# Reordering the last third of a fused attention and MLP kernel: one block's softmax ahead of another's convolution activation

## The chip, the core and the metric

The kernel runs on one NeuronCore of one Trainium2 chip. The metric is the device time of one execution in microseconds (us), lower is better. The engines are TensorE (PE in the profile; PEld is its weight load), VectorE (DVE), ScalarE (ACT), GpSimd (POOL) and SyncE (SP), which issues the DMAs.

## The reference

The input is 32 images of 32 channels and 16x16 pixels, float32. Two blocks follow each other; only the parts that run in the changed stretch of the kernel are written out.

```python
# block 0 (attention over channels, then an MLP)
h = biasfree_ln(x);  out = elgca_attn(h) + x          # depthwise 3x3, 1x1 projections, softmax over 8x8
m = biasfree_ln(out)
h = gelu(conv1x1(m, fc1_w) + fc1_b)                   # 32 -> 128 channels
h = h + gelu(depthwise3x3(h, pos_w) + pos_b)          # "conv" below
X = out + conv1x1(h, fc2_w) + fc2_b                   # 128 -> 32 channels

# block 1 (attention over the 256 pixels of an image)
q, k, v = X^T Wq + bq, X^T Wk + bk, X^T Wv + bv       # 256 x 32 each
a = softmax(q k^T, axis=1)                            # over the queries, 256 x 256 per image
y = X + (a v)^T
```

## The kernel before, in words

Images lie four to a column of 256 pixels: the 128 partitions are G = 4 groups ("quadrants") of 32 channels, so the 32 images make 8 *slots* (slot s, 4 images each) and 4 *chunks* (chunk k = slots 2k and 2k+1). The whole kernel is one program without loops over data on the chip. Each engine has a list of steps that is written out by hand, executed strictly in that order, and ordered against the other engines by semaphores alone (`wait_ge` on a count, `then_inc` on completion). The chunks go through the second half in the order `PIXEL_ORDER = (0, 2, 1, 3)`, so the slots are taken in the order 0, 1, 4, 5, 2, 3, 6, 7 (`slot_turn`). Chunk 1's depthwise convolution runs on VectorE (`conv_steps`), the other three chunks' on TensorE (`ON_PE = (0, 2, 3)`).

What one slot of block 1 needs, and the names and lines of it:

- TensorE `fc2_hidden_slots` and `fc2_conv_slots` (L356, L364) produce the MLP's output of chunk 3 in PSUM; VectorE `finish_block_slot` (L876) makes `X` of it. The input of the second is `acc`, which ScalarE's `conv_act` (L661) writes: four Gelus, counted by `conv_gelu`, after TensorE's nine `conv_taps` (L339).
- TensorE `project` (L387) makes queries and keys, `values` (L409) the values. VectorE `queries`/`query_slot` (L871, L881) moves the queries to SBUF, ScalarE `key_slot` (L671) the keys (counted by `k_ready`), VectorE `values` (L892) the values.
- TensorE `scores` (L416) writes four images' 256x256 scores of a slot into four PSUM banks, LOW (0 to 3) or HIGH (4 to 7).
- VectorE `maxima` (L899) takes the maxima, one instruction for each image.
- ScalarE `pixel_exp` (L692) makes the exponentials and their sums, two instructions (`jt` 0 and 1) for each image, eight for a slot; each image counts `exp_done` up by one. The last slot uses `pixel_exp_by_tokens` (L679), which goes through the four images once for each `jt`.
- VectorE `scale_values` (L904, L906; for slot 7 `scale_values_by_tokens`, L885, L887) divides the values by the sums. TensorE `weighted_values` (L429) multiplies. VectorE `finish` (L911) adds `X`, and SyncE stores (L208 a chunk, L211 a slot).

PSUM has eight banks of 2 KB for each partition, all in use in this stretch, so many waits on `exp_done`, `conv_gelu` or `y_ready` only say that a bank has been read and may be written again.

## Time and profile before

| what | value |
|---|---|
| time, three runs | 126.93, 127.6, 134.14 us; median 127.6 |
| the profiled execution | 126.93 us, span 125.0 us from the first to the last instruction |
| outside its span | 1.93 us |
| TensorE / weight load | 104.6 us busy (84%) / 55.2 us (44%) |
| ScalarE | 86.9 us busy (70%) |
| VectorE | 77.1 us busy (62%) |
| mean granted TensorE clock | 0.986 of full speed |

An engine's busy time is its sum over the whole kernel. It doesn't say which engine holds the others up in a given stretch: for that the timeline of each engine is read, with the idle time ahead of an instruction and what ended it.

### The profile page before, as it was taken

To read this page: it belongs to the slowest core of one execution; us is meant where nothing else is said; L and a number is where in the kernel's file an instruction comes from. 1 tells how busy PE (TensorE), PEld (TensorE's weight loads), DVE (VectorE), ACT (ScalarE), POOL (GpSimd) and SP (SyncE) were. 2 spreads that over 40 slices of the span, in tenths; PEclk is the share of its full clock that TensorE was granted. 3 is DMA by queue.
4 is the path that set the end of the run, shared out by engine and by line. 5 is a ranking of instruction groups with operands and counts; after the bars stand their busy time and mean duration, and the time that the engine had idled before them with its cause. 6 is when DMAs were issued, how large, how long until landed. Compare 5 with 4: busy or idle time off the path is not lost.

```text
span 125.0 us, 5386 instructions
## 1 busy us (share of the span) xinstructions
PE 104.6 (84%) x2464; PEld 55.2 (44%) x2464; DVE 77.1 (62%) x156; ACT 86.9 (70%) x205; POOL 1.9 (2%) x11
## 2 busy tenths in 40 slices
PE   0394999899998999969979978997979899977391
PEld 0041776755532478312645323244445565653140
DVE  0008983063404998995738798944655349889951
ACT  4078983769567727895119899873499996898960
POOL 4010000000000000000000000000000000000000
PEclk9999999999999999999999999999999999999959
DMA  3870000000000000000000000200000000200022
GB/s 70 291 283 5 0 5 5 5 0 5 5 5 5 3 5 8 5 0 0 5 0 5 0 5 7 77 5 0 5 0 5 0 0 5 84 5 3 0 84 84
DMA packets 1750, 3.40 MB, mean 27 GB/s; under 512 B 320, under 2 KB 576, under 8 KB 1728
## 3 DMA queue, kind: packets, MB, share of 16 engines
q1 hardware_dynamic: 1584, 3.03, 6.9%
q8 instruction: 19, 0.31, 1.0%
q10 hardware_dynamic: 144, 0.03, 0.2%
q14 instruction: 3, 0.02, 0.1%
HBM read 2.01 MB, written 1.05 MB: 24 GB/s over the span
## 4 chain that ended last, share of the span: by engine, by line
PE 67%; DVE 13%; ACT 11%; DMA 4%; issue 3%; DVEq 0%; ACTq 0%
PE ps L339 16%; PE ps L269 9%; PE ps L416 9%; DVE smax L899 7%; PE ps L324 5%; ACT prob L692 5%; PE ps L429 5%; PE ps L409 4%; DMA first<-first_in 4%; PE ps L258 3%; PE ps L236 3%; PE ps L387 3%; ACT hpad L652 3%; PE ps L349 2%; PE ps L247 2%
## 5 line engine op out<-in xcount | busy, mean ns | idle before, releaser
L339 PE MATMUL ps<-hpad,third 32*32 32x450 f32 (+2 forms) x864 | 32.0, 564 | 1.8 <-ACT hpad L652 1.8
L692 ACT ACTIVATE prob<-ps,smax 128x256 f32<-128x256 f32 x56 | 25.7, 480 | 6.6 <-DVE smax L899 6.5
L899 DVE TENSOR_REDUCE smax<-ps 128x2 f32<-128x512 f32 x32 | 20.2, 684 | 7.8 <-PE ps L416 7.7
L861 DVE SCALAR_TENSOR_TENSOR unit<-hpad,third,unit 128x544 f32<-128x544 f32 x32 | 23.2, 778 | 0.0
L339 PEld LDWEIGHTS ps<-hpad,third 32*32 32x32 f32 x864 | 12.6, 103 | 12.3 <-issue 7.4
L416 PE MATMUL ps<-rstd,swapped 32*128 32x256 f32 x128 | 12.5, 399 | 3.4 <-ACT swapped L671 1.3
L269 PE MATMUL ps<-npad,second 32*32 32x240 f32 (+2 forms) x576 | 13.5, 367 | 0.8 <-issue 0.6
L429 PE MATMUL ps<-prob,v_tok 128*32 128x256 f32 x128 | 10.0, 441 | 2.9 <-DVE v_tok L906 2.6
L416 PEld LDWEIGHTS ps<-rstd,swapped 32*128 32x128 f32 x128 | 7.9, 184 | 9.6 <-ACT prob L692 5.6
L692 ACT ACTIVATION_READ_ACCUMULATOR prob<-ps,smax 128x1 f32 x56 | 11.9, 212 | 0.0
L652 ACT ACTIVATE hpad<-ps,third 128x1024 f32<-128x1024 f32 x8 | 8.6, 1119 | 3.6 <-PE ps L324 3.6
L621 ACT ACTIVATE swapped<-ps 128x512 f32<-128x512 f32 x8 | 4.6, 593 | 7.8 <-PE ps L236 7.8
L269 PEld LDWEIGHTS ps<-npad,second 32*32 32x32 f32 x576 | 7.4, 103 | 5.8 <-issue 4.5
L785 DVE SCALAR_TENSOR_TENSOR npad<-x,first,rstd 128x256 f32<-128x256 f32 x8 | 3.5, 481 | 9.8 <-ACT rstd L630 9.8
L671 ACT ACTIVATE swapped<-ps,third 128x256 f32<-128x256 f32 x8 | 3.6, 472 | 7.7 <-PE ps L387 7.6
L236 PE MATMUL ps<-x,first 32*32 32x256 f32 x64 | 3.9, 553 | 5.2 <-DMA first<-first_in 5.2
L324 PE MATMUL ps<-m,third 32*128 32x512 f32 x32 | 7.4, 639 | 0.9 <-ACT prob L692 0.9
L429 PEld LDWEIGHTS ps<-prob,v_tok 128*32 128x32 f32 x128 | 4.0, 121 | 8.7 <-issue 3.5
L661 ACT ACTIVATE acc<-ps,third 128x512 f32<-128x512 f32 x12 | 7.3, 696 | 0.0
L247 PE MATMUL ps<-swapped,first 32*32 32x256 f32 x128 | 5.8, 446 | 1.6 <-ACT swapped L621 1.6
L387 PE MATMUL ps<-X,third 32*32 32x256 f32 x128 | 7.0, 380 | 0.0
L627 ACT ACTIVATE rstd<-ps,eps_col 128x512 f32<-128x512 f32 x8 | 5.4, 677 | 1.5 <-PE ps L247 1.5
(81 smaller groups left out, 121.2 us busy)
## 6 DMA issues: line engine op xcount, KB each, us to landing
x<-x_in SPq DMA_DIRECT2D x4, 256.0 KB, 5.5
y<-m SPq DMA_DIRECT2D x3, 256.0 KB, 2.5
third<-third_in SPq DMA_DIRECT2D x1, 456.5 KB, 6.7
second<-second_in SPq DMA_DIRECT2D x1, 453.5 KB, 5.7
y<-m SPq DMA_DIRECT2D x2, 128.0 KB, 1.9
first<-first_in ACTq DMA_DIRECT2D x1, 33.0 KB, 4.4
```

The lines of the kernel that those rows point to most:

```text
L236: last = pe.matmul(ps[quadrant(rotated(g, s)), banks[s % 4], 0:NPIX], c1("centre")[quadrant(g), :], slot((x, res1)[ln], s)[quadrant(g), :] ...
L247: last = pe.matmul(ps[quadrant(g), banks[s % 4], 0:NPIX], c1("mean")[quadrant(q), :], slot(swapped, s)[quadrant(q), :], start=True, stop=True)
L269: last = pe.matmul(inside(pixels(ps[quadrant(rotated(g, s)), banks[t], 0:NPIX]), tap), c2("attn_taps")[quadrant(g), tap * C:(tap + 1) * C] ...
L324: pe.matmul(ps[:, bank, :], c3("fc1_w")[quadrant(g), :], m[quadrant(g), k, :], start=True, stop=True).then_inc(fc1_done, 1)
L339: last = pe.matmul(inside(pixels(ps[quadrant(rotated(r, g)), banks[g], :]), tap), c3("taps")[quadrant(r), tap * C:(tap + 1) * C], inside(p ...
L387: last = pe.matmul(ps[quadrant(rotated(g, s)), bank, 0:NPIX], c3(w)[quadrant(g), :], slot(X, s)[quadrant(g), :], start=True, stop=True)
L416: last = pe.matmul(ps[:, banks[q], jt * NPIX:(jt + 1) * NPIX], slot(swapped, s)[quadrant(q), jt * P:(jt + 1) * P], slot(rstd, s)[quadrant( ...
L429: last = pe.matmul(ps[quadrant(g), bank, 0:NPIX], v_tok[:, s, at:at + C], prob[:, G * (slot_turn(s) % PROBS) + g, jt * NPIX:(jt + 1) * NPI ...
L652: act.activation(padded(hpad, h_first(k, g), 4, CENTRE), two(banks).rearrange("p g (t y s) -> p (g t) y s", t=2, s=SIDE), ACT.Gelu, bias=c ...
L692: last = act.activation(prob[:, G * (slot_turn(s) % PROBS) + g, jt * NPIX:(jt + 1) * NPIX], ps[:, banks[q], jt * NPIX:(jt + 1) * NPIX], AC ...
L861: dve.scalar_tensor_tensor(out=sums, in0=source, scalar=weight, in1=sums, op0=ALU.mult, op1=ALU.add).then_inc(unit_step, 1)
L899: dve.tensor_reduce(smax[:, s, 2 * q:2 * q + 2], ps[:, banks[q], :].rearrange("p (j i) -> p j i", j=2), AX_X, ALU.max, negate=True).then_i ...
```

## The change

Everything up to TensorE's `scores(5, (2, 3))` stays as it is. After that the three compute engines' lists are written in another order; the arithmetic and the number of compute instructions are the same, and SyncE's list is not touched.

- **ScalarE**: the keys of slots 2 and 3 and the exponentials of slot 2 come before the switch to the Gelu table and `conv_act(3)`; before, only after it. The exponentials of slot 3 (now in the image order 2, 3, 0, 1) follow the switch back, and the keys of slots 6 and 7 come after those of slot 3 instead of between slot 2's and slot 3's exponentials.
- **TensorE**: `values(1)`, the queries and keys and the scores of slot 2 move ahead of the last two convolution taps of chunk 3 (scores ahead of the last one). `weighted_values` of slots 4 and 5 come after the last tap, and `fc2` of chunk 3 comes after both halves of slot 3's scores. The weighted values of slot 2 come ahead of slot 6's scores.
- **VectorE**: `values(1)` comes before `scale_values(5)`; both `finish` of slots 4 and 5 come after the maxima of slot 2; `finish(2)`, `finish(3)` and `finish(6)` are each taken earlier in the list, `finish(6)` ahead of `scale_values_by_tokens(7, ...)`.
- Bank numbers change to suit, and `fc2_conv_slots` now waits for each of the four Gelus by itself.

```diff
--- before.py
+++ after.py
@@ -358,12 +358,13 @@
 
             def fc2_conv_slots(k, banks):
 
-                pe.wait_ge(conv_gelu, G * (ON_PE.index(k) + 1))
-                for t in range(2):
-                    for g in range(G):
-                        last = pe.matmul(ps[quadrant(g), banks[t], 0:NPIX], c3("fc2_rot")[:, g * C:(g + 1) * C],
-                                         acc_buf(k, g)[:, t * NPIX:(t + 1) * NPIX], start=False, stop=True)
-                    last.then_inc(fc2_done, 1)
+                for g in range(G):
+                    pe.wait_ge(conv_gelu, G * ON_PE.index(k) + g + 1)
+                    for t in range(2):
+                        ins = pe.matmul(ps[quadrant(g), banks[t], 0:NPIX], c3("fc2_rot")[:, g * C:(g + 1) * C],
+                                        acc_buf(k, g)[:, t * NPIX:(t + 1) * NPIX], start=False, stop=True)
+                        if g == G - 1:
+                            ins.then_inc(fc2_done, 1)
 
             def fc2_conv(k, bank):
 
@@ -564,55 +565,54 @@
             conv_taps(3, 4, 5, LOW)
             pe.wait_ge(exp_done, 12)
             scores(5, (2, 3), HIGH)
-            conv_taps(3, 5, 8, LOW)
+            conv_taps(3, 5, 7, LOW)
             pe.wait_ge(exp_done, 13)
-            key_slot(2, 4)
+            values(1, 4)
             pe.wait_ge(exp_done, 14)
-            key_slot(3, 5)
-            conv_taps(3, 8, 9, LOW)
-
+            key_slot(2, 5)
             pe.wait_ge(exp_done, 16)
             queries(1, (6, 7))
-            pe.wait_ge(conv_gelu, 9)
-            values(1, 0)
-            pe.wait_ge(conv_gelu, 10)
-            weighted_values(4, 1)
+            pe.wait_ge(v_ready, 3)
+            key_slot(3, 4)
+            conv_taps(3, 7, 8, LOW)
             pe.wait_ge(q_ready, 3)
             pe.wait_ge(k_ready, 6)
             scores(2, range(G), HIGH)
-            pe.wait_ge(v_ready, 3)
-            weighted_values(5, 0)
-            pe.wait_ge(conv_gelu, 12)
-            fc2_hidden_slots(3, (2, 3))
-            fc2_conv_slots(3, (2, 3))
+            conv_taps(3, 8, 9, LOW)
+            pe.wait_ge(exp_done, 17)
+            weighted_values(4, 4)
             pe.wait_ge(exp_done, 18)
+            weighted_values(5, 5)
+            pe.wait_ge(exp_done, 20)
+            scores(3, (2, 3), HIGH)
+            pe.wait_ge(y_ready, 4)
             scores(3, (0, 1), HIGH)
-            pe.wait_ge(y_ready, 3)
+            pe.wait_ge(conv_gelu, 10)
+            fc2_hidden_slots(3, (0, 1))
+            fc2_conv_slots(3, (0, 1))
             pe.wait_ge(X_ready, 4)
-            project("wq", 6, 1).then_inc(q_proj, 1)
-            key_slot(6, 2)
-            pe.wait_ge(y_ready, 4)
+            project("wq", 6, 2).then_inc(q_proj, 1)
+            key_slot(6, 3)
             pe.wait_ge(X_ready, 5)
             project("wq", 7, 0).then_inc(q_proj, 1)
-            key_slot(7, 3)
-            pe.wait_ge(exp_done, 20)
-            scores(3, (2, 3), HIGH)
+            key_slot(7, 1)
             pe.wait_ge(q_ready, 4)
-            values(3, 1)
+            values(3, 2)
+            pe.wait_ge(exp_done, 21)
+            weighted_values(2, 6)
             pe.wait_ge(q_ready, 5)
             pe.wait_ge(k_ready, 8)
             pe.wait_ge(v_ready, 4)
             scores(6, range(G), LOW)
             pe.wait_ge(exp_done, 24)
+            pe.wait_ge(y_ready, 5)
             scores(7, range(G), HIGH)
             pe.wait_ge(exp_done, 25)
-            weighted_values(2, 0)
-            pe.wait_ge(exp_done, 26)
-            weighted_values(3, 1)
+            weighted_values(3, 0)
             pe.wait_ge(exp_done, 7 * G)
-            weighted_values(6, 2)
+            weighted_values(6, 1)
             pe.wait_ge(exp_done, 8 * G - 2)
-            weighted_values(7, 3)
+            weighted_values(7, 2)
 
         @block.scalar
         def _(act):
@@ -757,15 +757,15 @@
             key_slot(5, 5)
             pixel_exp(4, HIGH)
             pixel_exp(5, HIGH)
+            key_slot(2, 5)
+            key_slot(3, 4)
+            pixel_exp(2, HIGH)
             act.preload_act_table_set(gelu_tables)
-            key_slot(2, 4)
-            key_slot(3, 5)
             conv_act(3, LOW)
             act.preload_act_table_set(exp_tables)
-            pixel_exp(2, HIGH)
-            key_slot(6, 2)
-            key_slot(7, 3)
-            pixel_exp(3, HIGH)
+            pixel_exp(3, HIGH, (2, 3, 0, 1))
+            key_slot(6, 3)
+            key_slot(7, 1)
             pixel_exp(6, LOW)
             pixel_exp_by_tokens(7, HIGH)
 
@@ -968,31 +968,30 @@
             maxima(5, (0, 1), HIGH, 5)
             scale_values(4)
             maxima(5, (2, 3), HIGH, 6)
+            values(1, 4)
             scale_values(5)
             queries(1, (6, 7))
-            values(1, 0)
-            finish(4, 1)
             maxima(2, range(G), HIGH, 7)
-            finish(5, 0)
-            finish_block_slot(6, 2)
-            finish_block_slot(7, 3)
-            maxima(3, (0, 1), HIGH, 8)
-            query_slot(6, 1)
+            finish(4, 4)
+            finish(5, 5)
+            maxima(3, (2, 3), HIGH, 8)
+            maxima(3, (0, 1), HIGH, 9)
+            scale_values(2)
+            finish_block_slot(6, 0)
+            finish_block_slot(7, 1)
+            query_slot(6, 2)
             query_slot(7, 0)
-            maxima(3, (2,), HIGH, 9)
-            values(3, 1)
-            maxima(3, (3,), HIGH, 9)
-            scale_values(2)
+            values(3, 2)
+            finish(2, 6)
             maxima(6, range(G), LOW, 10)
             scale_values(3)
             maxima(7, range(G), HIGH, 11)
+            finish(3, 0)
             scale_values(6)
-            finish(2, 0)
-            finish(3, 1)
+            finish(6, 1)
             scale_values_by_tokens(7, 0)
             scale_values_by_tokens(7, 1)
-            finish(6, 2)
-            finish(7, 3)
+            finish(7, 2)
```

What stands in a row on ScalarE, from the exponentials of slots 4 and 5 to the end. L671 are keys, L692 and L679 exponentials, L661 the Gelus of `conv_act(3)`. Before:

```order
L692 ACTIVATE prob,row_sum<-ps,smax 128x256 x16
L760 ACT_TABLE_LOAD
L671 ACTIVATE swapped<-ps,third 128x256 x2
L661 ACTIVATE acc<-ps,third 128x512 x4
L764 ACT_TABLE_LOAD
L692 ACTIVATE prob,row_sum<-ps,smax 128x256 x8
L671 ACTIVATE swapped<-ps,third 128x256 x2
L692 ACTIVATE prob,row_sum<-ps,smax 128x256 x16
L679 ACTIVATE prob,row_sum<-ps,smax 128x256 x8
```

and after the change:

```order
L692 ACTIVATE prob,row_sum<-ps,smax 128x256 x16
L671 ACTIVATE swapped<-ps,third 128x256 x2
L692 ACTIVATE prob,row_sum<-ps,smax 128x256 x8
L763 ACT_TABLE_LOAD
L661 ACTIVATE acc<-ps,third 128x512 x4
L765 ACT_TABLE_LOAD
L692 ACTIVATE prob,row_sum<-ps,smax 128x256 x8
L671 ACTIVATE swapped<-ps,third 128x256 x2
L692 ACTIVATE prob,row_sum<-ps,smax 128x256 x8
L679 ACTIVATE prob,row_sum<-ps,smax 128x256 x8
```

Eight exponentials (slot 2) have moved ahead of the two table loads and the Gelus; the last two keys (slots 6 and 7) have moved behind slot 3's eight exponentials and stand directly ahead of slot 6's.

What stands in a row at the end of VectorE's list, from the maxima of slot 7 on (L899 maxima, L904 and L906 `scale_values(6)`, L885 and L887 the two halves of slot 7's, L911 `finish`). Before:

```order
L899 TENSOR_REDUCE smax<-ps 128x2 x4
L904 RECIPROCAL row_inv<-row_sum 128x8
L906 TENSOR_TENSOR v_tok<-v_tok,row_inv 128x256
L911 TENSOR_TENSOR m<-ps,X 128x256 x2
L885 RECIPROCAL row_inv<-row_sum 128x4
L887 TENSOR_TENSOR v_tok<-v_tok,row_inv 128x128
L885 RECIPROCAL row_inv<-row_sum 128x4
L887 TENSOR_TENSOR v_tok<-v_tok,row_inv 128x128
L911 TENSOR_TENSOR m<-ps,X 128x256 x2
```

and after the change:

```order
L899 TENSOR_REDUCE smax<-ps 128x2 x4
L911 TENSOR_TENSOR m<-ps,X 128x256
L904 RECIPROCAL row_inv<-row_sum 128x8
L906 TENSOR_TENSOR v_tok<-v_tok,row_inv 128x256
L911 TENSOR_TENSOR m<-ps,X 128x256
L885 RECIPROCAL row_inv<-row_sum 128x4
L887 TENSOR_TENSOR v_tok<-v_tok,row_inv 128x128
L885 RECIPROCAL row_inv<-row_sum 128x4
L887 TENSOR_TENSOR v_tok<-v_tok,row_inv 128x128
L911 TENSOR_TENSOR m<-ps,X 128x256
```

The first L911 (slot 3) now stands between slot 7's maxima and `scale_values(6)`, the second (slot 6) between `scale_values(6)` and slot 7's scaling; only slot 7's stays at the end.

## Rows read from the trace of the kernel before

**Rows 1.** The page: busy time by engine, granted clock in 40 slices, the chain's shares by engine.
```profile
PE 104.6 (84%) x2464; PEld 55.2 (44%) x2464; DVE 77.1 (62%) x156; ACT 86.9 (70%) x205; POOL 1.9 (2%) x11
...
PEclk9999999999999999999999999999999999999959
...
PE 67%; DVE 13%; ACT 11%; DMA 4%; issue 3%; DVEq 0%; ACTq 0%
```

**Rows 2.** Timeline of ScalarE around `conv_act(3)`: start us, us, operation, idle before and releaser.
```profile
97.26 1.28 ACT L760 ACT_TABLE_LOAD   x1
98.56 0.84 ACT L671 ACTIVATE swapped<-ps,third 128x256 f32<-128x256 f32 x2
99.28 2.42 ACT L661 ACTIVATE acc<-ps,third 128x512 f32<-128x512 f32 x4
101.72 1.28 ACT L764 ACT_TABLE_LOAD   x1
104.11 0.47 ACT L692 ACTIVATE prob<-ps,smax 128x256 f32<-128x256 f32 x1 [1.11 <-DVE smax L899]
```

**Rows 3.** Timeline of TensorE from convolution tap 6 of 9 of chunk 3 on.
```profile
94.47 3.21 PE L339 MATMUL ps<-hpad,third 32*32 32x480 f32 x96
97.41 0.56 PE L387 MATMUL ps<-X,third 32*32 32x256 f32 x8
...
100.02 1.16 PE L409 MATMUL ps<-third,X 128*128 128x128 f32 x8 [0.43 <-ACT acc L661]
...
102.11 1.15 PE L416 MATMUL ps<-rstd,swapped 32*128 32x256 f32 x16
...
107.16 1.19 PE L387 MATMUL ps<-X,third 32*32 32x256 f32 x32
...
111.38 1.15 PE L416 MATMUL ps<-rstd,swapped 32*128 32x256 f32 x16 [0.87 <-DVE v_tok L892]
...
118.74 3.52 PE L429 MATMUL ps<-prob,v_tok 128*32 128x256 f32 x32 [1.89 <-DVE v_tok L906]
```

**Rows 4.** Timeline of VectorE, the same stretch to the end.
```profile
99.63 0.75 DVE L871 TENSOR_SCALAR rstd<-ps,third 128x512 f32<-128x512 f32 x1 [1.69 <-PE ps L387]
101.22 0.69 DVE L892 TENSOR_TENSOR v_tok<-ps,third 128x512 f32<-128x512 f32 x1 [0.84 <-PE ps L409]
...
112.58 2.48 DVE L899 TENSOR_REDUCE smax<-ps 128x2 f32<-128x512 f32 x4 [0.18 <-PE ps L416]
...
118.17 0.42 DVE L906 TENSOR_TENSOR v_tok<-v_tok,row_inv 128x256 f32<-128x256 f32 x1
118.52 0.75 DVE L911 TENSOR_TENSOR m<-ps,X 128x256 f32<-128x256 f32 x2
...
121.01 0.29 DVE L887 TENSOR_TENSOR v_tok<-v_tok,row_inv 128x128 f32<-128x128 f32 x1
...
122.34 0.42 DVE L911 TENSOR_TENSOR m<-ps,X 128x256 f32<-128x256 f32 x1 [0.70 <-PE ps L429]
```

**Rows 5.** Timeline of ScalarE: end of slot 2's exponentials, keys 6 and 7, slots 3, 6, 7.
```profile
107.63 0.24 ACT L692 ACTIVATION_READ_ACCUMULATOR prob<-ps,smax 128x1 f32 x1
108.29 0.84 ACT L671 ACTIVATE swapped<-ps,third 128x256 f32<-128x256 f32 x2 [0.43 <-PE ps L387]
109.02 0.47 ACT L692 ACTIVATE prob<-ps,smax 128x256 f32<-128x256 f32 x1
...
113.37 0.47 ACT L692 ACTIVATE prob<-ps,smax 128x256 f32<-128x256 f32 x1 [0.48 <-DVE smax L899]
...
120.47 0.29 ACT L679 ACTIVATION_READ_ACCUMULATOR prob<-ps,smax 128x1 f32 x1
```

**Rows 6.** Stretches near the end: busy us of each engine (instructions), PEclk, DMA share, GB/s.
```profile
117.00:118.00 1.00, 0.00 (x0) 0.00 (x0) 1.00 (x3) 1.00 (x7) 0.00 (x0) 1.00 0.00 0
118.00:118.70 0.70, 0.00 (x0) 0.00 (x0) 0.67 (x4) 0.70 (x5) 0.00 (x0) 0.88 0.00 0
118.70:119.50 0.80, 0.76 (x8) 0.46 (x12) 0.77 (x4) 0.80 (x5) 0.00 (x0) 0.50 0.00 0
```

## The prediction

> **What bounds the kernel now.** I read the page first. TensorE is busiest and carries two thirds of the chain that ended last, ScalarE 11% [rows 1]. That is an average over the kernel, and it would suggest that whatever keeps TensorE fed is a gain. The change touches only the time after 94.5 us, so I read the timelines of the engines from there on, and in each I looked at the idle time ahead of an instruction.
>
> From 97.26 us to the last exponential at 120.76 (120.47 + 0.29), ScalarE is almost never idle: two table loads, four keys, four Gelus and 32 exponentials [rows 2, 5]. Its idle spells are 1.11, 0.43 and 0.48, about 2.0 us in 23.5. TensorE's listed spells there are 0.43, 0.87 and 1.89 [rows 3]: it is the one that waits. What follows the last exponential is fixed: scaling, product, `finish`, store, 125.0 - 120.76 = 4.24 us. So this stretch is bound by ScalarE's list, by the waits in it, and from 112.58 on nearly as much by VectorE, which goes from the maxima of slot 6 to those of slot 7 and on to the scaling of slot 6 at 118.59 (118.17 + 0.42) without a gap of note [rows 4].
>
> The place where ScalarE's list hurts least before is the keys of slots 6 and 7. They stand at 108.29 to 109.13, ahead of slot 3's exponentials [rows 5]. So slot 6's scores (111.38) and their first maximum are made while ScalarE still has slot 3 to do; it waits only 0.48 us at 113.37.
>
> **The change, part by part.** Same instructions, so every cost is one of place. I walk through the engines with durations from the rows, against the profiled execution (126.93 us, span 125.0; the median of the runs is 0.67 us above it, from which I take nothing).
>
> Step 1, slot 2's scores come earlier. Three taps take 97.41 - 94.47 = 2.94, so 0.98 each [rows 3]. Now two follow at 94.47: 96.43. `values(1)` 1.1 (its row: 1.16 with the drain): TensorE is free at 97.53. Four projections (two keys, two queries) at 1.19 / 4 = 0.3 or a little less, minus the last tap of wait: 98.65. The key of slot 3 waits for VectorE's `values`, 97.63 + 0.69 = 98.32, which is in time. One tap, 99.63. Queries on VectorE: values to 98.32, scaling of slot 5 about 0.6, queries 0.75 [rows 4]: 99.65. Scores at 99.7, against 102.11 before: 2.4 us earlier.
>
> Step 2, slot 2's exponentials. Before, 102.11 to 104.11: 2.0 us from the start of the scores to the first exponential. Now 101.7. ScalarE has done two keys (0.84) since 97.26 and is idle for the rest: 101.7 - 97.26 - 0.84 = 3.6 us. Before, that time held a table load, the keys and the Gelus. This is the loss: the load and the Gelus that could have filled it stand behind the exponentials.
>
> Step 3, exponentials, load, Gelus, load. A slot of exponentials takes 107.63 + 0.24 - 104.11 = 3.76 [rows 2, 5]. 101.7 + 3.76 = 105.46; load 1.28 and 0.02 on either side: 106.76; Gelus 2.42: 109.2; load: 110.5 [rows 2]. `conv_done` comes at about 101.7, no wait. TensorE's and VectorE's work for slot 3 (scores in two halves of some 1.1 each from 105.5, four maxima of some 0.6 each) ends near 109.1 and is hidden under Gelus and load. Slot 3's exponentials start at 110.5 against 109.02, ending at 114.26.
>
> A load is 1.28 us in the trace both times, and work stands within 0.02 us ahead of it and behind it [rows 2]. The Trainium skill ("ScalarE: Activation LUTs", What ACT_TABLE_LOAD costs) puts another 1380 ns of drain beside the 1283 ns of the load. By that rule two switches alone on the path would add 2.76 us to my sum; by the rows they add none, and the rows are what I use.
>
> Step 4, keys of slots 6 and 7 after slot 3. They take 0.84 with 0.1 of overlap [rows 5]: 115.0. `scores(6)` waits for the second of them: TensorE starts at 115.05 against 111.38, **3.67 us later**. Everything else that it waits for is early: the fc2 product ends about 109.7, the last of the Gelus at 109.2 plus its two matmuls; X, queries and `values(3)` follow by 113; `weighted_values(2)` by 113.4. ScalarE now has nothing until slot 6's first maximum is there: 2.0 us after the scores' start, 117.05 against 113.37.
>
> Step 5, the end. From the start of slot 6's scores to the end of slot 6's scaling VectorE takes 118.59 - 111.38 = 7.21 [rows 3, 4], the two sets of maxima in it; so 122.26. `finish(3)` now stands ahead of the scaling: 0.35 (two took 0.75): 122.6. Product of slot 6 from 122.75, with the 0.15 that stood between these two before. `finish(6)` waits for it, and slot 7's scaling stands behind that wait, where before it had been ahead. This is a new wait with a queue behind it.
>
> The clock matters here. Before, TensorE did nothing from 117 to 118.74; the granted clock fell from full to half (1.2 GHz) in that spell, and the 32 matmuls of slots 6 and 7 took 3.52 us, 1.76 for a slot [rows 3, 6]. After the change TensorE pauses about 1.6 us before slot 6's scores (113.4 to 115.05). Slot 7's scores end about 117.3 (115.05 + 2 x 1.15), and slot 3's product waits for its scaling, which stands behind slot 6's maxima: 115.05 + 1.2 + 2.48 + 0.6 = 119.3, a pause of 2.0. A third comes before slot 6's product. Those are spells like the one that lost the clock. I take half clock for the last two slots: slot 6 to 124.5, `finish(6)` 0.42 to 124.97, first half of slot 7's scaling 0.5 (121.30 - 120.76 with the wake-up) to 125.4, product of slot 7 1.76 to 127.2, `finish` to 127.7, and store 125.0 - 122.76 = 2.24: **129.9**. ScalarE's last exponential, 117.05 + (120.76 - 113.37) = 124.44, is in time for this; by it alone the end would be 128.7.
>
> Sum: 129.9 - 125.0 = +4.9, time 126.93 + 4.9 = **131.8 us**, 3.9% slower. Its terms: 3.7 from the late keys and exponentials, 0.35 from `finish(3)`, about 0.85 from `finish(6)` ahead of slot 7's scaling.
>
> The waits on single Gelus in `fc2_conv_slots` gain at most the matmuls of three images, under 1 us, and they are hidden since X of slots 6 and 7 has 4 us to spare. The store of chunks is the same in order and is off the path until the last.
>
> **Not shown in the trace.** The clock under the new pattern of pauses. Lower bound: full clock in the last two products, 0.9 us a slot by half of 1.76. Then slot 6's product ends about 123.75, `finish` 124.2, scaling halves 124.7 and 125.15, the end 128.45: +3.45, **130.4**. Upper bound: half clock already at slot 6's scores, which costs one more full score step of about 1.0: **132.8**. A gain from slower clock has no reason; a gain from the order is the rival below. Between the bounds I stay with the 1.76, since the pause of 2.0 us is as long as the 1.89 of before.
>
> **Rivals.** *TensorE is the bound after all (faster).* It has 67% of the chain, and the change takes away its stops at `values(1)` (0.43) and ahead of slot 6's scores (0.87), perhaps also the 1.89 with the slow clock. If all three go, 126.93 - 3.19 = 123.7. It decides if slot 6's scores start before 111.38. Against it: they wait for a key that stands behind 16 exponentials, two loads and four Gelus on ScalarE, which from 101.7 on is 13.3 us of work by the rows.
>
> *The loss is there but small (within 2%).* Full clock, and the walk too slow by another 1 us: slot 2's scores at 99 instead of 99.7, since taps and projections overlap, and the wait behind `finish(6)` hidden by ScalarE's end. 130.4 - 1.1 = 129.3. It needs slot 6's scores before 114.3.
>
> *The loads drain.* If each load on the path stood 1.38 us from its neighbours: 131.8 + 2.76 = 134.6. The rows with 0.02 speak against it. The Trainium skill's page named above is where this would come from.
>
> **How the numbers follow.** Half clock at the end only, 131.8: 0.55. Full clock, 130.4: 0.19. Half clock from slot 6's scores, 132.8: 0.08. Draining loads 134.6: 0.01. Small loss 129.3: 0.12. TensorE bound 123.7: 0.05. The range 129.7 to 133.2 takes in the first three, 0.82, with 0.4 to 0.7 at each end for the sums' own error. Two per cent (2.5 us, 129.5) is about what a measurement of this kernel can tell from no change; slower than that are the first four, 0.83; within, 0.12; faster, 0.05.
>
> **What would show it.** Step 1: slot 2's scores start near 99.7, ahead of the last tap. Step 2: ScalarE has an idle spell of some 2 us or more before slot 2's first exponential, where it was 1.11. Step 3: the first Gelu of chunk 3 near 106.8. Step 4: the keys of slots 6 and 7 near 114.2, then about 2 us of idle ScalarE with VectorE's maxima as releaser. Step 5: the product of slot 6 near 122.8 at clock 0.5, VectorE idle ahead of `finish(6)`, and the scaling of slot 7 behind it with ScalarE long done. I am wrong if slot 6's scores begin before 114, or if VectorE's last part closes up faster than the same instructions did before.

## The result and the profile after

The changed kernel took 133.14 us (median of 4 runs, 132.29 to 133.79) against 127.27 us (median of 4, 126.22 to 134.14). The ratio is 1.0487, with a 95% interval of 1.0385 to 1.059: slower by nearly 5%. TensorE's clock fell for some microseconds in nearly every execution, and at changing places; the ratios compare the least disturbed executions, and below I compare one stretch of the traces.

The page of after, in the order of [rows 1]: busy time by engine, granted clock in 40 slices, the chain by engine.

```profile
PE 105.8 (80%) x2464; PEld 54.6 (41%) x2464; DVE 77.3 (58%) x156; ACT 87.1 (66%) x205; POOL 1.9 (1%) x11
...
PEclk9998699999999999999999999999999999999755
...
PE 64%; ACT 20%; DVE 6%; DMA 4%; issue 3%; ACTq 0%; SPq 0%
```

Hardly more work (the same 2464 matmuls, 105.8 us instead of 104.6; the mean granted clock was 0.957 instead of 0.986), in a span of 132.6 instead of 125.0. ScalarE's part of the chain went from 11% to 20%.

Not all of the 7.6 us are the change's. The last step that both kernels share is TensorE's second half of slot 5's scores. It starts at 93.41 us before and at 95.10 after, although nothing ahead of it was edited:

```profile
93.41 1.14 PE L416 MATMUL ps<-rstd,swapped 32*128 32x256 f32 x8
```

```profile
95.10 1.14 PE L417 MATMUL ps<-rstd,swapped 32*128 32x256 f32 x8
```

Here is a window of that shared part, of before and then of after (busy us of TensorE, its weight load, VectorE, ScalarE, GpSimd, then granted clock, DMA share, GB/s):

```profile
12.00:17.00 5.00, 4.74 (x161) 3.53 (x160) 4.89 (x16) 4.67 (x7) 0.00 (x0) 1.00 0.01 3
```

```profile
12.00:17.00 5.00, 5.00 (x99) 3.25 (x97) 4.86 (x15) 4.09 (x7) 0.00 (x0) 0.66 0.00 0
```

In the same five microseconds TensorE got a clock of 0.66 instead of 1.00 and started 99 matmuls instead of 161. So I measure everything from the start of slot 5's second scores to the end of the span and call this **the stretch**: 125.0 - 93.41 = 31.6 us before, 132.6 - 95.10 = 37.5 after, **+5.9 us**. The medians differ by as much, 133.14 - 127.27 = 5.9, but they include the front, so the match may be luck.

ScalarE's timeline in the stretch, beside [rows 2, 5]:

```profile
100.09 0.47 ACT L671 ACTIVATE swapped<-ps,third 128x256 f32<-128x256 f32 x1 [1.15 <-PE ps L388]
100.94 0.47 ACT L671 ACTIVATE swapped<-ps,third 128x256 f32<-128x256 f32 x1 [0.38 <-PE ps L388]
103.84 0.47 ACT L692 ACTIVATE prob<-ps,smax 128x256 f32<-128x256 f32 x1 [2.42 <-DVE smax L899]
...
107.61 1.28 ACT L763 ACT_TABLE_LOAD   x1
108.91 2.42 ACT L661 ACTIVATE acc<-ps,third 128x512 f32<-128x512 f32 x4
111.35 1.28 ACT L765 ACT_TABLE_LOAD   x1
112.64 0.47 ACT L692 ACTIVATE prob<-ps,smax 128x256 f32<-128x256 f32 x1
...
116.26 0.87 ACT L671 ACTIVATE swapped<-ps,third 128x256 f32<-128x256 f32 x2
119.22 0.47 ACT L692 ACTIVATE prob<-ps,smax 128x256 f32<-128x256 f32 x1 [2.09 <-DVE smax L899]
```

The brackets tell the story. ScalarE waits 1.15 + 0.38 + 2.42 = 3.95 us before slot 2's exponentials; then load, Gelus, load and slot 3 follow without a gap; the keys of slots 6 and 7 start at 116.26, and directly behind them stands a second wait, 2.09 us, for slot 6's first maximum. Before it was 0.48.

TensorE's timeline, beside [rows 3]:

```profile
101.84 1.15 PE L417 MATMUL ps<-rstd,swapped 32*128 32x256 f32 x16
...
115.28 1.07 PE L430 MATMUL ps<-prob,v_tok 128*32 128x256 f32 x16
117.23 2.01 PE L417 MATMUL ps<-rstd,swapped 32*128 32x256 f32 x32 [0.88 <-ACT swapped L671]
121.64 1.07 PE L430 MATMUL ps<-prob,v_tok 128*32 128x256 f32 x16 [2.39 <-DVE v_tok L906]
124.93 1.94 PE L430 MATMUL ps<-prob,v_tok 128*32 128x256 f32 x16 [2.22 <-ACT prob L679]
127.90 1.93 PE L430 MATMUL ps<-prob,v_tok 128*32 128x256 f32 x16 [1.04 <-DVE v_tok L887]
```

Slot 6's scores (117.23) are released by the key, as step 4 had it, but slot 2's product (115.28) ends only 0.88 us ahead of them. The three products of slots 3, 6 and 7 each have a pause ahead. The first takes 1.07 us, the same 16 matmuls of slots 6 and 7 take 1.94 and 1.93, at half clock (0.50 in both, the columns as above):

```profile
124.90:126.90 2.00, 1.94 (x16) 0.68 (x16) 0.00 (x0) 1.73 (x8) 0.00 (x0) 0.50 0.35 131
127.90:129.90 2.00, 1.93 (x16) 0.65 (x16) 0.27 (x2) 0.00 (x0) 0.00 (x0) 0.50 0.19 66
```

VectorE's last part, beside [rows 4]:

```profile
115.39 0.69 DVE L892 TENSOR_TENSOR v_tok<-ps,third 128x512 f32<-128x512 f32 x1 [0.87 <-PE ps L410]
...
124.35 0.42 DVE L906 TENSOR_TENSOR v_tok<-v_tok,row_inv 128x256 f32<-128x256 f32 x1
126.92 0.42 DVE L911 TENSOR_TENSOR m<-ps,X 128x256 f32<-128x256 f32 x1 [2.14 <-PE ps L430]
...
127.46 0.29 DVE L887 TENSOR_TENSOR v_tok<-v_tok,row_inv 128x128 f32<-128x128 f32 x1
...
129.89 0.42 DVE L911 TENSOR_TENSOR m<-ps,X 128x256 f32<-128x256 f32 x1 [1.73 <-PE ps L430]
```

The first line is the copy of chunk 3's values. At the end VectorE sits idle for 2.14 us ahead of `finish(6)`, while slot 7's scaling stands behind it. ScalarE had done the exponentials for its first half at 124.80 and the last of all at 126.63.

### The profile page after: what moved, and what is told of

Read it like the earlier page. It is cut to its first block, busy times and chain, and to the rows that moved or that the text cites. A ratio compares the mean times of both kernels' runs of the same rounds, so it can differ in the third digit from the quotient of the medians.

```text
span 132.6 us, 5385 instructions
## 1 busy us (share of the span) xinstructions
PE 105.8 (80%) x2464; PEld 54.6 (41%) x2464; DVE 77.3 (58%) x156; ACT 87.1 (66%) x205; POOL 1.9 (1%) x11
## 3 DMA queue, kind: packets, MB, share of 16 engines
HBM read 2.01 MB, written 1.05 MB: 23 GB/s over the span
## 4 chain that ended last, share of the span: by engine, by line
PE 64%; ACT 20%; DVE 6%; DMA 4%; issue 3%; ACTq 0%; SPq 0%
PE ps L339 18%; ACT prob L692 10%; PE ps L269 9%; PE ps L417 7%; PE ps L324 5%; DMA x<-x_in 4%; PE ps L430 4%; PE ps L258 3%; PE ps L247 3%; PE ps L388 3%; DVE smax L899 3%; PE ps L410 2%; ACT hpad L652 2%; PE ps L236 2%; PE ps L349 2%
## 5 line engine op out<-in xcount | busy, mean ns | idle before, releaser
L692 ACT ACTIVATE prob<-ps,smax 128x256 f32<-128x256 f32 x56 | 25.7, 480 | 9.5 <-DVE smax L899 9.1
L899 DVE TENSOR_REDUCE smax<-ps 128x2 f32<-128x512 f32 x32 | 20.0, 683 | 11.2 <-PE ps L417 11.2
L861 DVE SCALAR_TENSOR_TENSOR unit<-hpad,third,unit 128x544 f32<-128x544 f32 x32 | 23.2, 777 | 0.0
L430 PE MATMUL ps<-prob,v_tok 128*32 128x256 f32 x128 | 10.2, 446 | 7.0 <-DVE v_tok L906 2.8
L269 PE MATMUL ps<-npad,second 32*32 32x240 f32 (+2 forms) x576 | 14.1, 381 | 0.5 <-issue 0.5
L417 PE MATMUL ps<-rstd,swapped 32*128 32x256 f32 x128 | 11.1, 396 | 3.6 <-ACT swapped L671 2.2
L692 ACT ACTIVATION_READ_ACCUMULATOR prob<-ps,smax 128x1 f32 x56 | 11.8, 211 | 0.0
L417 PEld LDWEIGHTS ps<-rstd,swapped 32*128 32x128 f32 x128 | 7.4, 184 | 9.5 <-ACT prob L692 5.0
L671 ACT ACTIVATE swapped<-ps,third 128x256 f32<-128x256 f32 x8 | 3.7, 484 | 8.7 <-PE ps L388 8.7
L430 PEld LDWEIGHTS ps<-prob,v_tok 128*32 128x32 f32 x128 | 4.0, 121 | 13.2 <-ACT prob L692 5.6
L661 ACT ACTIVATE acc<-ps,third 128x512 f32<-128x512 f32 x12 | 7.3, 692 | 0.0
L911 DVE TENSOR_TENSOR m<-ps,X 128x256 f32<-128x256 f32 x8 | 3.4, 422 | 5.7 <-PE ps L430 5.7
```

The source lines that it names most:

```text
L269: last = pe.matmul(inside(pixels(ps[quadrant(rotated(g, s)), banks[t], 0:NPIX]), tap), c2("attn_taps")[quadrant(g), tap * C:(tap + 1) * C] ...
L417: last = pe.matmul(ps[:, banks[q], jt * NPIX:(jt + 1) * NPIX], slot(swapped, s)[quadrant(q), jt * P:(jt + 1) * P], slot(rstd, s)[quadrant( ...
L430: last = pe.matmul(ps[quadrant(g), bank, 0:NPIX], v_tok[:, s, at:at + C], prob[:, G * (slot_turn(s) % PROBS) + g, jt * NPIX:(jt + 1) * NPI ...
L661: act.activation(acc_buf(k, g), ps[:, banks[g], :], ACT.Gelu, bias=c3("pos_b")[:, g:g + 1]).then_inc(conv_gelu, 1)
L692: last = act.activation(prob[:, G * (slot_turn(s) % PROBS) + g, jt * NPIX:(jt + 1) * NPIX], ps[:, banks[q], jt * NPIX:(jt + 1) * NPIX], AC ...
L861: dve.scalar_tensor_tensor(out=sums, in0=source, scalar=weight, in1=sums, op0=ALU.mult, op1=ALU.add).then_inc(unit_step, 1)
```

## The experiments

**Keys between the halves of slot 3's exponentials.** On the changed kernel, ScalarE only (`pixel_exp` gets a count `ahead` of maxima already used, so that it can be called for two halves):

```diff
-            pixel_exp(3, HIGH, (2, 3, 0, 1))
+            pixel_exp(3, HIGH, (2, 3))
             key_slot(6, 3)
             key_slot(7, 1)
+            pixel_exp(3, HIGH, (0, 1), 2)
```

> The changed kernel with one edit on ScalarE: the keys of slots 6 and 7 stand between the two halves of slot 3's exponentials instead of behind them. Measure: the stretch from the start of TensorE's scores of slot 5's second half to the end of the span, 31.6 us before (93.41 to 125.0) and 37.5 us after the change (95.10 to 132.6). Theory (slot 6's scores wait for keys that stand behind slot 3's exponentials): the keys are there 1.7 us earlier, but TensorE then still has slot 2's product ahead of slot 6's scores, so the scores start 0.9 us earlier and slot 6's first exponential 1.0 us earlier; stretch 36.5. Rival (the place of the keys is free, what was lost is TensorE's clock and the order of TensorE's own list): stretch 37.2 to 37.8.

Stretch 133.1 - 96.49 = 36.6, where 36.5 was expected. The keys and ScalarE's first exponential of slot 6, then TensorE's product of slot 2 and scores of slot 6 (VectorE's line numbers are one higher):

```profile
115.85 0.85 ACT L671 ACTIVATE swapped<-ps,third 128x256 f32<-128x256 f32 x2
...
119.67 0.47 ACT L692 ACTIVATE prob<-ps,smax 128x256 f32<-128x256 f32 x1 [1.15 <-DVE smax L900]
```

```profile
116.67 1.07 PE L430 MATMUL ps<-prob,v_tok 128*32 128x256 f32 x16
117.67 2.05 PE L417 MATMUL ps<-rstd,swapped 32*128 32x256 f32 x32
```

Counted from the stretch's start, the exponential comes at 23.2 us instead of 24.1. The place of the keys costs 0.9 us, not the 1.8 by which they are earlier (19.4 instead of 21.2 us): slot 6's scores now start directly behind slot 2's product.

**The last addition of slot 6 behind slot 7's scaling.** On the changed kernel, VectorE only:

```diff
-            finish(6, 1)
             scale_values_by_tokens(7, 0)
             scale_values_by_tokens(7, 1)
+            finish(6, 1)
             finish(7, 2)
```

> The changed kernel with one edit on VectorE: the last addition of slot 6 (finish) stands behind both halves of slot 7's scaling, as in the kernel before. Theory (slot 7's scaling is held by the wait for slot 6's product, 2.14 us of idle VectorE in the trace of after): the scaling ends about 0.5 us behind the last exponential, slot 7's product follows slot 6's without the pause of 1.04 us; stretch 36.4 instead of 37.5. Rival (TensorE at half clock and its own list set the end): no change, 37.2 to 37.8.

Stretch 131.2 - 95.13 = 36.1, a gain of 1.4 us where 1.1 was expected. The ratio to before is 1.0462 (1.0379 to 1.0545). TensorE's last products, then VectorE's two scalings and the addition:

```profile
124.95 3.44 PE L430 MATMUL ps<-prob,v_tok 128*32 128x256 f32 x32 [2.23 <-ACT prob L679]
```

```profile
125.06 0.29 DVE L887 TENSOR_TENSOR v_tok<-v_tok,row_inv 128x128 f32<-128x128 f32 x1
...
126.89 0.29 DVE L887 TENSOR_TENSOR v_tok<-v_tok,row_inv 128x128 f32<-128x128 f32 x1
127.09 0.42 DVE L911 TENSOR_TENSOR m<-ps,X 128x256 f32<-128x256 f32 x1
```

The pause of 1.04 us between the two products is gone, 32 matmuls run as one group, and they take 3.44 us where the two groups of 16 took 1.94 + 1.93. Only VectorE's list was edited, so TensorE's list alone does not set the end. Some 0.2 us of the 1.4 may be the clock: it was 0.55 in these products, and 0.50 in those of the next kernel, which took 3.64.

**Both edits together**, run twice.

> The changed kernel with both small edits: keys of slots 6 and 7 between the halves of slot 3's exponentials, and the last addition of slot 6 behind slot 7's scaling. Theory (the two losses lie one behind the other on the same chain and add): 37.5 - 0.9 - 1.4 = 35.2 us of stretch. Rival (they overlap, the second hides the first): 36.0.

> The kernel with both small edits once more. Theory (its first trace was 1.6 us longer than the sum of the two edits because the clock fell already at the fc2 product of chunk 3, which is chance): if the clock holds there, slot 6's scores 21.2 us behind slot 5's second scores and a stretch of 35.2; if not, 22.7 and 36.8 again. Rival (the edits do not add): scores at 21.2 and yet 36.0 or more.

The first trace gave 36.8, more than theory (35.2) and rival (36.0) allowed. The second gave 130.5 - 95.27 = 35.2: the two edits add, 37.5 - 35.2 = 2.3 against 0.9 + 1.4. What differed is the clock at chunk 3's fc2 product, the first trace and then the second (columns as above):

```profile
108.90:112.50 3.60, 3.47 (x32) 1.42 (x32) 1.67 (x5) 3.57 (x8) 0.00 (x0) 0.53 0.00 0
```

```profile
110.39:112.60 2.21, 2.20 (x32) 1.16 (x32) 1.80 (x5) 2.19 (x3) 0.00 (x0) 1.00 0.00 0
```

The same 32 matmuls, from ScalarE's second Gelu on, took 3.5 us at a clock of 0.53 and 2.2 at full clock. TensorE had paused ahead of them for 1.42 and 1.41 us. Slot 6's scores came 22.7 us into the stretch in the first trace and 21.2 in the second, which is the difference.

**The changed front with the old tail.** The keys as in the first experiment, and:

```diff
@@ TensorE @@
-            pe.wait_ge(exp_done, 21)
-            weighted_values(2, 6)
...
             scores(7, range(G), HIGH)
             pe.wait_ge(exp_done, 25)
-            weighted_values(3, 0)
+            weighted_values(2, 0)
+            pe.wait_ge(exp_done, 26)
+            weighted_values(3, 1)
@@ VectorE @@
-            finish(2, 6)
             maxima(6, range(G), LOW, 10)
             scale_values(3)
             maxima(7, range(G), HIGH, 11)
-            finish(3, 0)
             scale_values(6)
-            finish(6, 1)
+            finish(2, 0)
+            finish(3, 1)
             scale_values_by_tokens(7, 0)
             scale_values_by_tokens(7, 1)
+            finish(6, 2)
```

> The front of the changed kernel (slot 2's scores and exponentials ahead of the Gelus) with the tail of the kernel before: keys of slots 6 and 7 between the halves of slot 3's exponentials, slot 2's product behind the scores of slots 6 and 7, VectorE's last part in its old order. Theory (most of the loss lies in the late keys and in the tail's order, and the front alone costs the rest): slot 6's scores start when the values of chunk 3 are through, 1.95 us earlier than after the change, slot 6's exponentials 1.9 us earlier, and from there to the end 11.6 us as before instead of 13.4; stretch 33.8, so 2.2 us above before, 3.7 below after. Rival (the front is the whole loss, the tail only follows it): stretch 36.5 to 37.5. Second rival (the front is free): 31.6 to 32.2.

Stretch 131.5 - 96.51 = 35.0, 1.2 us over the expectation. Ratio 1.0463 (1.0372 to 1.0555). Slot 6's scores on TensorE, and the instruction on VectorE that released them:

```profile
117.62 2.10 PE L417 MATMUL ps<-rstd,swapped 32*128 32x256 f32 x32 [0.88 <-DVE v_tok L892]
```

```profile
116.79 0.69 DVE L892 TENSOR_TENSOR v_tok<-ps,third 128x512 f32<-128x512 f32 x1 [0.87 <-PE ps L410]
```

I had timed this wait too short. The values of chunk 3 lie in a LOW bank, and the scores may not overwrite it before VectorE has copied them: they start 21.1 us into the stretch, 1.0 us earlier than after the change and not 1.95.

**The same, with the values of chunk 3 last.**

```diff
@@ TensorE, ahead of the scores of slot 6 @@
-            pe.wait_ge(q_ready, 4)
-            values(3, 2)
...
-            pe.wait_ge(v_ready, 4)
             scores(6, range(G), LOW)
             scores(7, range(G), HIGH)
             pe.wait_ge(exp_done, 25)
+            values(3, 0)
```

VectorE copies these values behind the first maximum of slot 7, and the wait for the copy stands ahead of slot 7's product.

> The kernel with the changed front and the old tail, with one more edit: the values of chunk 3 are made behind the scores of slots 6 and 7, so that those scores no longer wait for VectorE's copy of them. Theory (in the kernel without this edit slot 6's scores, at 21.1 us of the stretch, waited only for that copy, and the keys had been there since 20.2): scores at 20.3, slot 6's exponentials directly behind slot 3's at 22.2, and the stretch 34.2 instead of 35.0 if the clock doesn't fall early. What is left against the kernel before, 2.6 us, is then the front alone. Rival (another wait stands right behind, on TensorE or VectorE): no change, 34.8 to 35.2.

Stretch 131.6 - 97.57 = 34.0. Slot 6's scores on TensorE, then ScalarE's first exponentials of slots 3 and 6:

```profile
117.91 1.15 PE L417 MATMUL ps<-rstd,swapped 32*128 32x256 f32 x16 [1.19 <-ACT swapped L670]
```

```profile
115.11 0.47 ACT L691 ACTIVATE prob<-ps,smax 128x256 f32<-128x256 f32 x1
...
119.90 0.47 ACT L691 ACTIVATE prob<-ps,smax 128x256 f32<-128x256 f32 x1 [0.31 <-DVE smax L899]
```

They start 20.3 us into the stretch, released by the key again, and ScalarE waits 0.31 us. What is left over before, 34.0 - 31.5 = 2.5 us (31.5 from the two traces of before), goes with the new front: slot 3's exponentials start 115.11 - 97.57 = 17.5 us into the stretch, against 109.02 - 93.41 = 15.6 before, and the two keys, which stood ahead of them before, are still among them. Slot 6's first exponential is 2.4 us later than before (22.3 against 20.0), and from there to the end the two differ by 0.1.

**The late keys alone, in the kernel before.**

```diff
             pixel_exp(2, HIGH)
+            pixel_exp(3, HIGH)
             key_slot(6, 2)
             key_slot(7, 3)
-            pixel_exp(3, HIGH)
```

> The kernel before with one edit on ScalarE: the keys of slots 6 and 7 stand behind slot 3's exponentials. Theory: keys from 112.8 instead of 108.3 us, slot 6's scores at 113.6 instead of 111.4, slot 6's first exponential 2.2 us later, and the end with it: stretch 33.8 instead of 31.6, a ratio to before of 1.017, a little more if TensorE's clock falls earlier in the longer pause. Rival (VectorE's two sets of maxima and TensorE's own list set the end, ScalarE's keys are free): 31.6 to 32.0, ratio 1.00.

Stretch 128.2 - 94.49 = 33.7. TensorE's scores of slots 6 and 7, then ScalarE:

```profile
114.81 2.01 PE L416 MATMUL ps<-rstd,swapped 32*128 32x256 f32 x32 [3.21 <-ACT swapped L671]
```

```profile
113.87 0.84 ACT L671 ACTIVATE swapped<-ps,third 128x256 f32<-128x256 f32 x2
116.80 0.47 ACT L692 ACTIVATE prob<-ps,smax 128x256 f32<-128x256 f32 x1 [2.09 <-DVE smax L899]
```

The wait of 2.09 us, the very number of the changed kernel, comes with this one edit. The timed ratio, 1.0317 (1.021 to 1.0425), is above the expected 1.017; the stretch accounts for 2.1 of its 4 us, and the front of this trace was 1.1 us later.

**Filling TensorE's pauses.** On the changed kernel, with `fill` the form of L430:

```diff
+            fill(10, 0)
             weighted_values(3, 0)
+            pe.wait_ge(exp_done, 26)
+            fill(15, 1)
             pe.wait_ge(exp_done, 7 * G)
             weighted_values(6, 1)
+            fill(5, 2)
```

> The changed kernel with 30 additional matmuls on TensorE that nothing reads: 10 ahead of slot 3's product, 15 between slot 3's and slot 6's, 5 between slot 6's and slot 7's, each of the form of L430 (128x256, stationary 128x32), so that TensorE's pauses of 2.39, 2.22 and 1.04 us in the trace of after shrink to well under 1 us. Theory (half the clock in the last two products costs 0.87 us for each, 1.94 against 1.07 for slot 3's): the granted clock stays at 1.00 to the end, the products take 1.07, the stretch from slot 5's second scores to the end is 35.8 instead of 37.5. Rival (the pauses are not what brings the clock down, or the products wait for VectorE anyway): stretch 37.2 to 37.8, products 1.9 each.

Stretch 132.0 - 95.54 = 36.5, between the two. The two products:

```profile
126.05 1.07 PE L430 MATMUL ps<-prob,v_tok 128*32 128x256 f32 x16 [0.56 <-ACT prob L689]
...
128.16 1.07 PE L430 MATMUL ps<-prob,v_tok 128*32 128x256 f32 x16 [0.22 <-DVE v_tok L897]
```

and the clock at the fc2 product and in the tail:

```profile
110.60:114.30 3.70, 3.57 (x32) 1.42 (x32) 1.69 (x4) 3.67 (x9) 0.00 (x0) 0.54 0.00 0
121.40:128.20 6.80, 6.01 (x96) 3.44 (x99) 5.39 (x16) 6.35 (x28) 0.00 (x0) 1.00 0.11 40
```

The products took 1.07 us each. From slot 6's scores to the end it is 132.0 - 118.34 = 13.7 us instead of 132.6 - 117.23 = 15.4: the 1.7 of the theory. The clock had fallen earlier, at the fc2 product, and that put slot 6's scores 0.7 us later into the stretch. This is one trace, but in all six traces of kernels with pauses of 2.4 and then 1.9 to 2.2 us there and nothing in them (after twice, the keys' edit, the `finish` edit, both edits twice) these products ran at a clock of 0.50 to 0.55.

**Second traces of both kernels.**

> The kernel before, once more, for a second trace of it. Theory (the 1.1 to 3.1 us by which every other trace is behind before the changed stretch begins, 94.5 to 96.5 us against 93.41, are chance of the front part, which all kernels share): the start of the changed stretch lies somewhere in 93 to 97 us, and the stretch itself is again 31.6 us to within 0.2. Rival (the first trace of before is typical, and another order late in the program slows the front): 93.4 again to within 0.3.

> The changed kernel once more, for a second trace. Theory (the stretch is set by waits and repeats unless the clock falls inside it): slot 6's scores 22.1 us behind slot 5's second scores, the last two products at half clock, stretch 37.5 to within 0.3. Rival (the clock falls at a place that changes from run to run, as in the kernel with both small edits, where it fell at the fc2 product of chunk 3): slot 6's scores 22.5 to 23.5 us behind, stretch 37.8 to 38.8.

Before again: stretch 124.5 - 93.12 = 31.4. After again: 135.3 - 97.83 = 37.5. The stretch of these two kernels repeats to 0.2 us, where that of both edits together moved by 1.6 with the clock. Its start moved by 2.7 us between the two traces of after. Over all traces of this study it lay between 93.1 and 97.8. For before both were early (93.4, 93.1), so I can't exclude from traces alone that part of the front's delay is systematic; the timed runs of before reached 134.8 us, so either its front or its stretch is longer at times too. The product of slots 6 and 7 in the second trace of before:

```profile
118.46 1.71 PE L429 MATMUL ps<-prob,v_tok 128*32 128x256 f32 x24 [1.89 <-DVE v_tok L906]
```

The same pause of 1.89 us as in [rows 3], and here the clock did not fall: 24 matmuls in 1.71 us. It made little difference in this tail: from slot 6's scores to the end it is 13.4 us here and 13.6 in the first trace.

The timed runs don't show what the stretches show of the edits. The ratios to before are 1.0462 (`finish`), 1.0463 (old tail), 1.0437 (both) and 1.0448 (fillers), beside 1.0487 of after, with intervals of at least 0.8 points on either side. The keys' kernel took 131.83 to 136.01 us, the one with the values last 131.0 and 133.43. The old tail's ratio is hardly below that of after, though its stretch is 2.5 us shorter. So the edits are evidence for what the waits cost inside the stretch, and it is not shown that any of them shortens the whole kernel.

**A new order, built on the kernel before.** The core of it:

```diff
@@ TensorE @@
+            scores(2, range(G), HIGH)
             values(1, 0)
             weighted_values(4, 1)
-            scores(2, range(G), HIGH)
-            weighted_values(5, 0)
...
-            values(3, 1)
             scores(6, range(G), LOW)
             scores(7, range(G), HIGH)
+            values(3, 0)
+            weighted_values(5, 1)
-            weighted_values(2, 0)
+            weighted_values(2, 2)
@@ ScalarE @@
+            pixel_exp(3, HIGH, (0, 1))
             key_slot(6, 2)
             key_slot(7, 3)
-            pixel_exp(3, HIGH)
+            pixel_exp(3, HIGH, (2, 3), 2)
```

> An order built on the kernel before, from what the runs showed to be on the path. The Gelus of chunk 3 stay ahead of slot 2's exponentials; slot 2's scores go ahead of the values of chunk 1 (start 100.4 instead of 102.1 us in the time of the trace before); the keys of slots 6 and 7 stand between the halves of slot 3's exponentials; slot 5's product and the values of chunk 3 move behind the scores of slots 6 and 7, where TensorE had paused 1.89 us. Theory (ScalarE's list with its waits sets the end, and TensorE's pause cost the clock): slot 6's scores at 110.1 instead of 111.4, slot 6's first exponential at 112.1 instead of 113.4, clock near 1.0 to the end, stretch 29.9 instead of 31.6; ratio to before 0.987. Rival (TensorE, which now has seven steps of 1.07 us in 7.6 us behind slot 6's first exponentials, becomes the bound in the tail, or VectorE with its 8.4 us of work there): stretch 31.0 to 32.5, ratio 1.00.

> The new order once more, for a trace of one of its executions with the clock at full. Theory: its timed executions with a mean clock above 0.99 took 125.6 to 126.6 us, so at such a clock the stretch is 30 to 30.8 us, with slot 6's scores about 16.7 behind slot 5's second scores. Rival (VectorE's list in the tail is the bound and the stretch is above 31 at any clock): 31 to 32.3.

Its ratio to before is 0.9871 with an interval of 0.9777 to 0.9965, and the median of all 13 runs is 127.92 against 129.66 us for 17 of before beside them. The traces don't show the gain: stretches of 32.3 and 31.3, where the theory had 29.9 and, at full clock, at most 30.8. Both lie where the rivals had them. Slot 2's and slot 6's scores in the second trace, and the stretch's clock there:

```profile
104.08 1.15 PE L416 MATMUL ps<-rstd,swapped 32*128 32x256 f32 x16 [0.85 <-DVE rstd L872]
...
113.75 3.82 PE L416 MATMUL ps<-rstd,swapped 32*128 32x256 f32 x32 [1.46 <-ACT swapped L671]
```

```profile
113.75:117.60 3.85, 3.85 (x33) 2.44 (x33) 2.36 (x5) 2.83 (x13) 0.00 (x0) 0.56 0.01 2
```

Slot 6's scores come at 16.7 us of the stretch, as expected, against 18.0 before. But in both traces the clock fell at them, and in the second the two groups took 3.82 us instead of some 2. The case for which it was run again, the clock at full, did not come. That this order is faster than before by about 1% is likely from the ratio and not shown by a trace.

## Why the prediction had the direction right and the size too small

The direction was right, and so was the chain of waits: the loss comes from the order on ScalarE and VectorE, not from TensorE's work. What failed is the size, by the terms of steps 1 and 5 and by the base, and step 4's account of what else slot 6's scores wait for: +3.9% predicted, +4.9% measured. 133.14 us lies just inside the range of 129.7 to 133.2, but 1.0487 on the median of before that I was given, 127.6, is 133.8 and outside. In the stretch I had 129.9 - 93.41 = 36.5 us; it is 37.5.

- **Step 1, mis-sized by 0.45 us.** Slot 2's scores were to start 6.3 us into the stretch and start at 101.84 - 95.10 = 6.7. I took 0.98 us for a tap from three taps that overlap with the projections; in a row two took 98.30 - 96.16 = 2.14. The four projections and the tap took 101.84 - 99.39 = 2.45, not 2.1.
- **Steps 2 and 3, right, carrying that 0.45.** Slot 2's exponentials, the load and slot 3's exponentials start at 8.7, 12.5 and 17.5 us of the stretch, predicted 8.3, 12.1 and 17.1. The loads stand 0.02 us from their neighbours again.
- **Step 4, right in the releaser, wrong in the rest.** Slot 6's scores start 22.1 us into the stretch (predicted 21.6), released by the key, and it is 2.0 us more to slot 6's first exponential. The two kernels with moved keys confirm the cause. But "everything else that it waits for is early" did not hold: the values of chunk 3 were to be through by 113 and slot 2's product by 113.4, 19.6 and 20.0 us into the stretch. They were through at 116.08 and 116.35, 21.0 and 21.3 into it. So moving the keys gave 0.9 us of the 3.7 that I had booked as "late keys and exponentials".
- **Step 5, right in order, mis-sized by about 0.5 us.** `finish(6)` holds slot 7's scaling (2.14 us of idle VectorE), and moving it gives 1.4 us where I had booked 0.85. Up to slot 6's product the step was exact, 7.7 us behind its scores. But a product of 16 matmuls at half clock takes 1.94 us by itself; I had halved a group of 32 and got 1.76. From its start to `finish` it is 1.99 us both times, 0.2 more than in the sum, and from `finish(6)` to slot 7's product it is 0.64 us instead of 0.43.
- **The base.** I took the profiled execution, 126.93, and nothing from its distance to the median. That left out 0.67 us. Its front was among the earliest of all traces (93.41).

The bill by the runs, in us of stretch, from 31.5 to 37.5: what is left with the new front alone 2.5; slot 2's product, chunk 3's values and `finish(3)` ahead of things that are awaited, 1.2; place of the keys 0.9; `finish(6)` ahead of slot 7's scaling 1.4. The second term is what remains between two kernels with several edits and isn't measured piece by piece. The clock has no line of its own: with fillers 1.7 us of the changed tail went away, so part of these terms is the price of waits at half clock, while in before's tail the clock cost 0.2.

The rivals fall. "TensorE is the bound" asked for slot 6's scores earlier than before, 18.0 us into the stretch, and they come at 22.1. The two edits on ScalarE and VectorE move the end with TensorE's work unchanged. The loads don't drain. The loss is not within 2%. The full-clock bound did not occur in either trace of after, and neither did the upper one: slot 6's and slot 7's scores took 2.01 us, at full clock.

## What to carry to other kernels

Where each engine's list is strict, read an instruction's place by what stands behind it: an addition that nobody waits for cost 1.4 us because the awaited scaling was queued behind its wait. A step that others wait for can stand between two halves of work that is ready, and when it is moved, look for the wait that was hidden just behind it: here 1.8 us earlier gave 0.9. Compare traces from the last shared instruction on, since the front alone moved by 4.7 us here.

## What the runs showed of the hardware

TensorE's granted clock fell from full to half after pauses of 1.4 to 2.4 us, but not after each of them: a pause of 1.89 us lost it in one trace of before and kept it in the other (and pauses of 1.88 to 1.90 us at the same place lost it with the old tail and kept it in two more kernels), and a pause of 1.42 us ahead of the fc2 product kept it in both traces of after and lost it in two kernels with the same list up to there. Matmuls that nothing reads, put into the pauses, went with a clock of 1.00 through 6.8 us and a tail shorter by 1.7 us in the one trace taken. What decides whether a pause loses the clock stays open.

A table load takes 1.28 us, and work stands within 0.02 us ahead of it and behind it, in both kernels.
